# A five-layer graph-attention kernel: the turn between layers as one pipeline over seven node batches, and edge loads split 64 + 9

## The chip, the cores and the metric

One core of one Trainium2 chip runs the whole kernel in one launch. The metric is the device time of that core in microseconds (us); lower is better.

## The reference

3125 nodes with 64 features, 103125 edges sorted by destination (2 x 50000 drawn ones and one self loop for each node). First a relational layer, then five attention layers with two heads. Cut to what matters:

```python
h = relu(layernorm(x))
m = (einsum('ni,rio->rno', h, W0)[etype, src] + b0) * weight1     # relational layer
x = x + segment_sum(m, dst) + h @ loop_weight
h = relu(layernorm(x))
for l in range(5):                       # edges, and once more a self loop without edge features
    xt  = h @ W[l]                       # 64 -> 2 heads x 64
    x_j = xt[src] + edge_attr @ eW[l].T + eb[l];   x_i = xt[dst]
    alpha = leaky_relu(([x_i, x_j] * att[l]).sum(-1), 0.2)
    a = segment_softmax(alpha, dst)
    h = segment_sum(x_j * a, dst).mean(heads) + b[l]
    if l < 4: h = relu(h)
out = x + h
```

## The kernel before

Nodes stand in 25 blocks of 128; `NODE_BATCHES` groups them by four blocks into `SB` = 7 batches, the last with one block. Edges stand in 832 tiles of 128 slots, 8 tiles to a group, 104 groups (`NG`), walked as 4 turns (`NIT`) of 26 groups (`TURN`). Each engine has a program of its own; semaphores order them. `arrived` is, on TensorE, a semaphore wait followed by a tiny matmul (L841), and on GpSimd a wait followed by a tiny add (L512). `order.link` on VectorE is an instruction and a wait for it.

**Stage 1, edges.** Four arrays (dst, src, type, weight) are loaded from HBM with one row of 1408 edges (5632 bytes) per partition: 73 full rows in one DMA (L572) and a last short row of 341 edges in another (L573), all eight issued by SyncE after VectorE has filled the whole target with a blank value (L1081, L1082). SyncE then issues the loads of x and of small weights and the clearing of two DRAM tables (L584, L587). VectorE waits for all of them (`edges_in`), cuts indices apart (L1092), and builds one-hot masks; TensorE counts with them; from these come the slot positions (`pos`, L1202). GpSimd scatters the edges to their slots with 806 indirect DMAs (L516).

**Stage 2, relational layer.** GpSimd gathers 832 tiles of 128 rows (L546 into `area`), VectorE multiplies, TensorE adds up. VectorE also makes the one-hot arrays that later layers read back from DRAM.

**Stage 3, five attention layers.** In each:

1. *Turn.* From `hT_l` (features by nodes) TensorE makes the attention terms at_dst and at_src of all blocks (L985, 4 columns each), then turns `hT_l` back (L991), then makes `xt` (L1002, 128 columns). VectorE adds the bias and the leaky ReLU to the terms (L1429 to L1432), which releases GpSimd: 25 indirect DMAs (L559), one per block, write them to the first slot of each node in `fill_dram`. VectorE splits at_src into three bf16 parts (L1436 to L1441; before the last it waits for `slot_vals`, a load that ScalarE issues at L1661). ScalarE copies `xt` from PSUM (L1658) and stores it to the DRAM table `tab1` (L1665). It also copies the turned h (L1667) and splits it into three bf16 parts (L1675) with VectorE's subtractions between (L1444).
2. *Scores.* In 13 rounds of 8 groups SyncE loads one-hot arrays (L729, L732), TensorE multiplies (L1016), VectorE masks and reduces (L1452, L1458). Then VectorE's scans over `filled` (loaded back from `fill_dram`, L1683) give the softmax weights.
3. *Messages.* GpSimd gathers from `tab1` 7 of the 8 tiles of each group (L546 into `ring`, 728 tiles per layer); the eighth is made by TensorE from masks (L924, L936). VectorE weights them (L1556, L1560), TensorE adds up per node (L883).
4. *End of the layer.* VectorE copies the sums (L1569) and adds the self loops batch by batch (L1580 to L1583), TensorE transposes (L1060), ScalarE copies (L1716), TensorE multiplies with `w_out_l` (L1068, N = 512), VectorE applies the ReLU into `hT_l` (L1587). After the last layer TensorE multiplies all blocks with `w_out` (L1073) and VectorE adds x (L1590).

GpSimd's gathers wait for indices in `idx_stage`, which hold a whole turn of 26 groups. The wait is taken at a few groups only:

```python
GATES = {0: 1, 2: 3, 4: 7, 8: 12, 13: TURN - 1}
...
if j in GATES:
    arrived(staged, it * TURN + GATES[j] + 1)
```

VectorE raises `staged` as it finishes a group (L1566). So the gathers of a layer's first turn of 26 groups need nothing of this layer but `tab1_out`; those of the second turn need groups of the first done, and at group 13 all 26 of them.

Of the kernel before, what the change touches and what calls it, by code (L numbers as in the profile page):

```python
# [5 lines left out]
ALU = mybir.AluOpType  # L6
ACT = mybir.ActivationFunctionType
AX = mybir.AxisListType.X
F32 = mybir.dt.float32
# [28 lines left out]
NOWHERE = 8191  # L38
assert GE % BUF3 == 0 and GFULL == GE - 2 and 0 < PREST
# [51 lines left out]
XC = HEADS * D + 2 * HEADS  # L91
LB = 8
LH = LB // 2
PER_LAYER = 226 - 104 + 2
FILL_ROWS = SL // P // 16
SB = (NB + 3) // 4
HB = ((NB + 7) // 8, (NB + 3) // 8)
# [32 lines left out]
def build_gnn(nc, x, src, dst, edge_attr_16, edge_type_8, edge_weight1, L0_gnn_weight, L0_gnn_h_bias,  # L130
# [18 lines left out]
    with ExitStack() as ctx:  # L149
# [26 lines left out]
        w_layer = sb("w_layer", [D, HEADS * D])  # L176
# [63 lines left out]
        h_rows = mask_in_sb[:].rearrange("p k b e -> p (k b e)")[:, 0:4 * NB * D].bitcast(F32)  # L240
# [56 lines left out]
        with ExitStack() as zero:  # L297
# [7 lines left out]
            with ExitStack() as nodes:  # L305
                xt_sb = sb("xt_sb", [P, NB, HEADS * D], F32, nodes)
            filled = sb("filled", [P, GS, 4], F32, zero)

            with ExitStack() as stage:
                s_src = sb("s_src", [P, 2, HEADS, NB], F32, stage)  # L310
            with ExitStack() as stage:
                lo_hot_n = sb("lo_hot_n", [P, LB, GS], BF16, stage)
                hi_hot_n = sb("hi_hot_n", [P, LB, G * NB], BF16, stage)
# [3 lines left out]
            with ExitStack() as stage:  # L317
                onehot = sb("onehot", [P, 2, G, P], F32, stage)
                weighted = sb("weighted", [P, 2, G // 2, D], F32, stage)
                sums_in = sb("sums_in", [P, 2, G, ACC], F32, stage)  # L320
            with ExitStack() as stage:
                sums = sb("sums", [P, NB, ACC], F32, stage)
# [3 lines left out]
        scores, running, total = scores_all[:], run_total[:, 0], run_total[:, 1]  # L326

# [54 lines left out]
        at_done = sem("at_done")  # L382
# [14 lines left out]
        xt_copied = sem("xt_copied")  # L397
# [23 lines left out]
        h_turned = sem("h_turned")  # L421
        h_copied = sem("h_copied")
# [58 lines left out]
        att0 = bank(7, P, G, P)  # L481

# [5 lines left out]
        def _(pool):  # L488
# [66 lines left out]
            with order.loop(LAYERS, 2 + NIT * len(GATES)) as l:  # L555

                arrived(fill_ready, l + 1)
                for b in range(NB):
                    pool.indirect_dma_start(  # L559
                        fill_dram, bass.IndirectOffsetOnAxis(ap=start_row[:, b:b + 1], axis=0),  # L560
                        node_terms[:, b, :], None).then_inc(fill_out, 16)
                arrived(tab1_out, l * 16 + 16)
                with order.loop(NIT, len(GATES)) as i:
                    gather(tab1, ring_rows, (l + 1) * NIT + i, POOL_N, POOL_AT)

        @block.sync
        def _(sp):
            sp.wait_ge(edges_blank, 2)
            weight_rows = edge_t[:, 0, :, :].rearrange("g k e -> g (k e)")
            for rows, line in ((edge_i[:, 0, :], dst), (edge_i[:, 1, :], src), (edge_i[:, 2, :], edge_type_8),  # L570
                               (weight_rows, edge_weight1.rearrange("e o -> (e o)"))):
                sp.dma_start(rows[0:GFULL], line[0:GFULL * CE].rearrange("(g k) -> g k", k=CE)).then_inc(edges_in, 16)  # L572
                sp.dma_start(rows[GFULL:GFULL + 1, 0:EREST],  # L573
                             line[GFULL * CE:E].rearrange("(o k) -> o k", o=1)).then_inc(edges_in, 16)
# [171 lines left out]
        def _(pe):  # L746
# [151 lines left out]
            def add_up(l, i):  # L898
# [18 lines left out]
                for k in range(PE_TURN + 1):  # L917
# [10 lines left out]
                    if k > 0:  # L928
# [7 lines left out]
                        nc.tensor.matmul(pe_xt(k - 1), src_rowsT[:, (k - 1) % 2, :], w_layer[:],  # L936
# [42 lines left out]
            with pe.Fori(0, LAYERS) as l:  # L979

                layer_w = w_ext[:, bass.ds(l, 1), :].rearrange("i o c -> i (o c)")
                for n, (b0, nb) in enumerate(NODE_BATCHES):
                    arrived(hT_done, l * SB + n + 1, 4)
                    for b in range(b0, b0 + nb):
                        mm = nc.tensor.matmul(bank(4, P, 2 * HEADS, b * 2 * HEADS), hT_l[:, b * P:(b + 1) * P],  # L985
                                              layer_w[:, HEADS * D:XC], start=True, stop=True)
                mm.then_inc(at_done, 1)

                def turn_back(b, place):

                    return nc.tensor.transpose(place, hT_l[:, b * P:(b + 1) * P], ident[0:D, 0:D])  # L991

                for b in range(NB - 1):
                    mm = turn_back(b, bank(5 + b // 8, P, D, b % 8 * D))
                mm.then_inc(h_turned, 1)
                for n, (b0, nb) in enumerate(NODE_BATCHES):
                    if n >= 4:
                        arrived(xt_copied, l * SB + n - 3, n % 4)
                    if n == SB - 1:
                        turn_back(NB - 1, bank(n % 4, P, D, HEADS * D))  # L1000
                    for b in range(b0, b0 + nb):
                        mm = nc.tensor.matmul(bank(n % 4, P, HEADS * D, (b - b0) * HEADS * D), hT_l[:, b * P:(b + 1) * P],  # L1002
                                              layer_w[:, 0:HEADS * D], start=True, stop=True)
                    mm.then_inc(xt_done, 1)

                pe.wait_ge(h_copied, l * 2 + 2)
# [14 lines left out]
                pe.wait_ge(xt_copied, l * SB + SB)  # L1021
# [31 lines left out]
                for n in range(SB + 1):  # L1053
                    if n < SB:
                        b0, nb = NODE_BATCHES[n]
                        if n >= 2:
                            pe.wait_ge(sumsT_ready, l * SB + n - 1)
                        arrived(sums_full, l * SB + n + 1, 5 + n % 2)
                        for b in range(b0, b0 + nb):
                            mm = nc.tensor.transpose(bank(5 + n % 2, LOOP + 1, P, (b - b0) * P),  # L1060
                                                     sums[:, b, 0:LOOP + 1], ident[:])
                        mm.then_inc(sums_turned, 1)
                    if n > 0:
                        b0, nb = NODE_BATCHES[n - 1]
                        if n > 4:
                            pe.wait_ge(hT_done, (l + 1) * SB + n - 4)
                        arrived(sumsT_ready, l * SB + n, (n - 1) % 4)
                        nc.tensor.matmul(bank((n - 1) % 4, D, nb * P), w_out_l[:], sumsT[:, b0 * P:(b0 + nb) * P],  # L1068
                                         start=True, stop=True).then_inc(outT_done, 1)

            pe.wait_ge(hT_done, (LAYERS + 1) * SB)
            for b in range(NB):
                mm = nc.tensor.matmul(bank(b // 8, P, D, (b % 8) * D), sumsT[:, b * P:(b + 1) * P],  # L1073
                                      w_out[:, LAYERS - 1, :], start=True, stop=True)
# [668 lines left out]
```

## Time and profile before

| | us |
|---|---|
| median of 3 runs | 7586.49 (7581.89 to 7604.18) |
| profiled execution, its own time | 7586.65 |
| its span | 7584.8 |
| GpSimd busy in the span | 5362.1 (71%) |
| TensorE matmul busy | 4931.6 (65%) |
| VectorE busy | 4300.6 (57%) |

Busy time of an engine leaves out the gaps between its instructions. An indirect DMA on GpSimd is busy for 0.94 to 0.96 us and is followed by a gap of 0.30 us that counts as "issue". The chain of waits goes back from the last instruction and says what each step waited for.

### The profile page before, as it was taken

How to read it: one execution, taken by the hardware profiler on the slowest of the kernel's cores; microseconds unless marked ns; L12 is line 12 of the kernel's file. 1: busy time of each engine (PE TensorE's matmuls, PEld its weight loads, DVE VectorE, ACT ScalarE, POOL GpSimd, SP SyncE). 2: the span in 40 equal slices, each digit the busy share in tenths (PEclk: the TensorE clock that was granted, in tenths of full speed). 3: DMA queues.
4: the chain of work that ended last, by engine and by line, in shares of the span. 5: the costliest groups of instructions: out<-in, count | busy, mean ns of one | idle time of the engine just before them, and what ended most of it. 6: DMA issues, size and time to landing. Idle time of an engine off the chain costs nothing.

```text
span 7584.8 us, 142653 instructions
## 1 busy us (share of the span) xinstructions
PE 4931.6 (65%) x45048; PEld 4339.7 (57%) x45049; DVE 4300.6 (57%) x12175; ACT 556.7 (7%) x1778; POOL 5362.1 (71%) x5624
## 2 busy tenths in 40 slices
PE   2655555455444578676498774887675977649876
PEld 2544444344444468665487663776664866538765
DVE  6655554777666765335764348553367533486433
ACT  0000000000000011010011010110001110101100
POOL 0577776677775777775777757777667777577775
PEclk9655555555555789786798766997777987669877
DMA  3222233566665767556586546775574755558754
GB/s 83 47 69 70 69 75 90 151 207 199 186 190 170 240 185 235 163 172 184 159 243 189 169 128 199 222 223 170 146 235 145 239 174 171 152 171 241 212 164 119
DMA packets 839560, 1261.96 MB, mean 166 GB/s; under 512 B 382630, under 2 KB 493760, under 8 KB 837711
## 3 DMA queue, kind: packets, MB, share of 16 engines
q1 hardware_dynamic: 513982, 615.89, 27.0%
q0 software_dynamic: 172896, 274.67, 15.2%
q10 hardware_dynamic: 152185, 364.98, 14.1%
q8 instruction: 288, 4.72, 0.3%
q14 instruction: 209, 1.71, 0.1%
HBM read 1079.08 MB, written 175.91 MB: 165 GB/s over the span
## 4 chain that ended last, share of the span: by engine, by line
POOL 64%; issue 23%; PE 5%; DVE 4%; DMA 3%; SPq 1%; ACT 0%; POOLq 0%; DVEq 0%; ACTq 0%
POOL ring L546 42%; POOL area L546 10%; POOL slots L516 10%; DMA hi_hot_n<-hihot_dram 1%; POOL fill_dram L559 1%; PE ps L1068 1%; PE ps L985 1%; PE ps L883 1%; SPq L573 1%; DMA fill_dram<-empty_fill 1%; DVE sj_part L1458 0%; POOL gate L512 0%; PE ps L1016 0%; PE ps L924 0%; DMA ea_dram<-area 0%
## 5 line engine op out<-in xcount | busy, mean ns | idle before, releaser
L546 POOL DMA_INDIRECT ring<-tab,idx_stage x3640 | 3588.4, 986 | 1094.3 <-issue 1093.0
L883 PE MATMUL ps<-sums_in,onehot 128*128 128x100 f32 x8320 | 1364.0, 315 | 563.7 <-DVE sums_in L1560 563.7
L883 PEld LDWEIGHTS ps<-sums_in,onehot 128*128 128x128 f32 x8320 | 1177.2, 219 | 693.7 <-issue 612.2
L1556 DVE TENSOR_TENSOR ps<-ring,ps 128x256 f32<-128x256 f32 (+2 forms) x1560 | 531.1, 340 | 1729.7 <-DMA ring<-tab,idx_stage 1118.8
L924 PE MATMUL ps<-h_parts,mask_in_sb 128*128 128x192 bf16 x13000 | 1300.7, 263 | 37.0 <-issue 37.0
L924 PEld LDWEIGHTS ps<-h_parts,mask_in_sb 128*128 128x128 fp8e4 x13000 | 1177.2, 105 | 62.0 <-issue 44.2
L546 POOL DMA_INDIRECT area<-tab,idx_stage x832 | 800.7, 962 | 250.7 <-issue 249.8
L516 POOL DMA_INDIRECT slots<-payload,pos x806 | 796.4, 988 | 234.9 <-issue 223.3
L1016 PE MATMUL ps<-s_src,lo_hot_n 128*128 128x50 bf16 x12480 | 434.7, 197 | 251.8 <-DMA hi_hot_n<-hihot_dram 216.6
L1016 PEld LDWEIGHTS ps<-s_src,lo_hot_n 128*128 128x128 bf16 x12480 | 411.3, 105 | 275.0 <-DVE picked_n L1452 137.9
L883 PE MATMUL ps<-area 128*128 128x64 f32 x1664 | 381.2, 424 | 277.3 <-DVE area L1366 277.3
L883 PEld LDWEIGHTS ps<-area 128*128 128x128 f32 x1664 | 362.2, 330 | 299.0 <-issue 299.0
L1556 DVE TENSOR_TENSOR weighted<-ring,ps 128x256 f32<-128x256 f32 (+2 forms) x1560 | 505.9, 324 | 0.3
L841 PE MATMUL ps<-nothing 128*128 128x1 bf16 x819 | 148.8, 182 | 508.8 <-DVE ea_turned L1342 237.5
L1560 DVE TENSOR_TENSOR sums_in<-ps,weighted 128x256 f32<-128x256 f32 x1040 | 441.3, 424 | 35.5
L841 PEld LDWEIGHTS ps<-nothing 128*128 128x128 bf16 x819 | 104.2, 128 | 615.3 <-DVE ea_turned L1342 268.0
L512 POOL TENSOR_TENSOR gate<-gate 128x1 int32<-128x1 int32 x204 | 43.1, 211 | 547.5 <-DVE pos L1202 241.1
L1378 DVE TENSOR_SCALAR mask_sb<-src_in_sb,iota_blk 128x256 fp8e4<-128x256 uint16 x1300 | 407.8, 389 | 0.0
L791 PE MATMUL ps<-snap,lo_hotT 128*128 128x25 f32 x1650 | 366.7, 389 | 2.1
L791 PEld LDWEIGHTS ps<-snap,lo_hotT 128*128 128x128 f32 x1650 | 357.6, 331 | 8.4 <-DVE snap L1195 0.2
L1452 DVE TENSOR_TENSOR picked_n<-ps,hi_hot_n 128x400 f32<-128x400 f32 x520 | 271.2, 569 | 109.9 <-PE ps L1016 89.4
L1699 ACT CAST src_parts<-ps 128x192 bf16<-128x192 f32 x520 | 165.4, 318 | 1875.8 <-PE ps L924 1865.2
(303 smaller groups left out, 5370.2 us busy)
## 6 DMA issues: line engine op xcount, KB each, us to landing
onehot<-onehot_dram SPq DMA_DIRECT2D x520, 512.0 KB
mask_in_sb<-mask_dram ACTq DMA_DIRECT2D x460, 400.0 KB
lo_hot_n<-lohot_dram SPq DMA_DIRECT2D x260, 512.0 KB
ring<-tab,idx_stage POOLq DMA_INDIRECT x3640
onehot_dram<-area ACTq DMA_DIRECT2D x104, 512.0 KB
row_in<-rows_dram SPq DMA_DIRECT2D x75, 704.0 KB
mask_dram<-mask_sb ACTq DMA_DIRECT2D x52, 800.0 KB, 4.0
ea_in_sb<-ea_dram SPq DMA_DIRECT2D x624, 64.0 KB
```

Of the source, the lines that this page charges most:

```text
L516: pool.indirect_dma_start(slots, bass.IndirectOffsetOnAxis(ap=pos[0:rows, q, k:k + 1], axis=0), payload[0:rows, q, k * W_PAY:(k + 1) * W_P ...
L546: pool.indirect_dma_start(ring_rows[:, starts[j] + u, :], None, table, bass.IndirectOffsetOnAxis(ap=idx_stage[:, t:t + 1], axis=0),).then_ ...
L791: mm = nc.tensor.matmul(bank(3 + q, TE, NB, k * NB), lo_hotT[:, q, k, :], snap[:, q, k, :], start=True, stop=True)
L841: nc.tensor.matmul(bank(b, P, 1, BANK - 1), nothing16[:], nothing16[:, 0:1], start=True, stop=True)
L883: return nc.tensor.matmul(ps[:].rearrange("p k c -> p (k c)")[:, bass.ds(off, sums_in.shape[1])], onehot, sums_in, start=False, stop=True, ...
L924: mm = nc.tensor.matmul(pe_rows(k), mask_in_sb[:, k % MASKS, b, :], h_parts[:, :, b, :], start=(b == 0), stop=(b == NB - 1))
L1016: mm = nc.tensor.matmul(bank(4 + q % LH, P, HEADS * NB, u * HEADS * NB), lo_hot_n[:, q, u * P:(u + 1) * P], s_src3[:, k, :, :].rearrange(" ...
L1378: last = V.tensor_scalar(mask_sb[:, c, :, b, :], src_in_sb[:, c, :, :], iota_blk[:, b:b + 1], None, ALU.is_equal, saturate=False)
L1452: V.tensor_tensor(sj_picked[:, q % LH, :, :, :], bank(4 + q % LH, P, G * HEADS * NB).rearrange("p (u h b) -> p u h b", u=G, h=HEADS), hi_h ...
L1556: order.step(V.tensor_tensor(place, rows[:, :, head * D:(head + 1) * D], weights_ps[:, head, u0:u1].unsqueeze(2).to_broadcast([P, u1 - u0, ...
L1560: last = V.tensor_tensor(sums_in[:, q, half * (G // 2):(half + 1) * (G // 2), 0:D], first_head, weighted[:, half], ALU.add)
L1699: nc.scalar.copy(src_parts[:, k % 2, :], pe_rows(k)).then_inc(rows_split, 1)
```

## The change

* **Edge loads.** Rows 0 to 63 of each array are one DMA, rows 64 to 72 another, the short row a third. The first kind waits for nothing; the blank fill covers rows 64 to 74 only. dst and src are issued by SyncE, type and weight by ScalarE.
* **One product.** `w_now` holds xt's 128 columns, the 4 attention columns and a 64-column identity, 196 in all. One matmul per block gives xt, the terms and the turned h; two blocks share a PSUM bank (13 halves, banks 2, 3, 4, 7). ScalarE copies halves into `node_out`, of which `xt_rows`, `at_dst`, `at_src` and `h_rows` are views.
* **Pipeline.** Per batch: self loops, transpose, copy, update, ReLU, product, copy, terms; TensorE's step n does the transposes of batch n, the update of n - 1 and the product of n - 2.
* **Scatters by batch.** GpSimd waits for each of 7 batches (`fill_ready`) and scatters its blocks.
* **Last layer's end apart.** It multiplies with `w_out` by batch, without the update and the ReLU that it does not use.
* `slot_vals` is loaded at the start of `attend`, after the previous loop of copies.

```diff
+GEVEN = 64
+XN = XC + D
+HALVES = (NB + 1) // 2
+OUT_BANKS = (2, 3, 4, 7)
@@ gpsimd
-                arrived(fill_ready, l + 1)
-                for b in range(NB):
-                    pool.indirect_dma_start(
+                for n, (b0, nb) in enumerate(NODE_BATCHES):
+                    arrived(fill_ready, l * SB + n + 1)
+                    for b in range(b0, b0 + nb):
+                        pool.indirect_dma_start(
...
@@ sync
+            for rows, line in edge_lines[0:2]:
+                load_even_rows(sp, rows, line)
             sp.wait_ge(edges_blank, 2)
...
+            for rows, line in edge_lines[0:2]:
+                load_last_rows(sp, rows, line)
@@ tensor
+            def project(l, n):
+                b0, nb = NODE_BATCHES[n]
+                for m in range(2 * n, min(2 * n + 2, HALVES)):
+                    place = OUT_BANKS[m % 4]
+                    if m >= 4:
+                        pe.wait_ge(node_copied, l * HALVES + m - 3)
+                    arrived(hT_done, l * SB + n + 1, place)
+                    for b in range(2 * m, min(2 * m + 2, NB)):
+                        mm = nc.tensor.matmul(bank(place, P, XN, b % 2 * XN), hT_l[:, b * P:(b + 1) * P], w_now[:],
+                                              start=True, stop=True)
...
+            with pe.Fori(0, LAYERS - 1) as l:
+                attend(l)
+                for n in range(SB + 2):
                     if n < SB:
...
+                        turn_sums(l, n)
+                    if 1 <= n <= SB:
+                        update(l, n - 1)
+                    if n == 2:
+                        pe.wait_ge(w_now_in, l + 2)
+                    if n >= 2:
+                        project(l + 1, n - 2)
+            attend(LAYERS - 1)
+            for n in range(SB + 1):
+                if n < SB:
+                    turn_sums(LAYERS - 1, n)
+                if n > 0:
+                    b0, nb = NODE_BATCHES[n - 1]
+                    pe.wait_ge(sumsT_ready, (LAYERS - 1) * SB + n)
+                    for b in range(b0, b0 + nb):
+                        mm = nc.tensor.matmul(bank(b // 8, P, D, b % 8 * D), sumsT[:, b * P:(b + 1) * P],
+                                              w_out[:, LAYERS - 1, :], start=True, stop=True)
@@ vector
-            V.memset(edge_i[:], NOWHERE).then_inc(edges_blank, 1)
+            V.memset(edge_i[GEVEN:GE], NOWHERE).then_inc(edges_blank, 1)
...
+            with order.loop(LAYERS - 1, PER_LAYER + NIT * LOOP_STEPS) as l:
+                attend(l)
+                for n in range(3):
+                    add_loops(n)
+                for n in range(SB + 1):
+                    if n < SB:
+                        update(l, n)
+                    if n + 3 < SB:
+                        add_loops(n + 3)
+                    if n > 0:
+                        node_scores(l + 1, n - 1)
@@ scalar
+            def attend(l):
+
+                act.dma_start(slot_vals[:].rearrange("p h t -> p (h t)"),
+                              ce_dram[bass.ds(l, 1)].rearrange("o p c -> (o p) c")).then_inc(ce_in, 16)
+                act.wait_ge(node_copied, l * HALVES + HALVES)
+                act.dma_start(tab1.rearrange("(b p) c -> p b c", p=P), xt_rows).then_inc(tab1_out, 16)
                 nc.scalar.copy(w_out_l[:], w_out[:, bass.ds(l, 1), :].rearrange("k o c -> k (o c)"))
...
+            with order.loop(LAYERS - 1, 1) as l:
+                attend(l)
+                load_weights(l + 1)
+                for n in range(SB + 2):
+                    if n < SB:
+                        place_sums(l, n)
+                    if n >= 2:
+                        for m in range(2 * n - 4, min(2 * n - 2, HALVES)):
+                            place_nodes(l + 1, m)
```

## Rows read from the trace of the kernel before

**Rows 1.** The page's chain that ended last, share of the span by engine.

```profile
POOL 64%; issue 23%; PE 5%; DVE 4%; DMA 3%; SPq 1%; ACT 0%; POOLq 0%; DVEq 0%; ACTq 0%
```

**Rows 2.** GpSimd's waits, whole span: us in total, times, longest.

```profile
POOL gate L512 <- DVE pos L1202: 241.1, 2, 229.0
POOL gate L512 <- DVE node_terms L1432: 237.1, 5, 49.4
```

**Rows 3.** Timeline, first 120 us: start, us, engine, line.

```profile
5.52 1.23 DVE L1082 MEMSET edge_t<- 75x1408 f32 x1 [0.24 <-issue]
...
38.72 0.38 SPq L572 DMA_DIRECT2D edge_t<-in_edge_weight_dram  x1
...
72.42 0.89 DVE L1092 TENSOR_SCALAR part_i<-edge_i 75x1408 int32<-75x1408 int32 x1 [64.94 <-DMA edge_t<-in_edge_weight_dram]
...
75.84 34.09 SPq L587 DMA_DIRECT2D fill_dram<-empty_fill  x1
```

**Rows 4.** Busy time in stretches; last three columns granted clock, DMA share, GB/s.

```profile
22.00:38.00 16.00, 0.00 (x0) 0.00 (x0) 0.00 (x0) 0.00 (x0) 0.00 (x0) 1.00 0.06 26
...
4492.00:4509.00 17.00, 15.10 (x79) 14.10 (x79) 2.32 (x9) 0.26 (x1) 0.22 (x2) 0.50 0.02 4
...
4523.00:4560.00 37.00, 20.25 (x481) 19.44 (x481) 24.48 (x34) 6.11 (x6) 28.83 (x30) 0.59 0.95 243
```

**Rows 5.** DMA issues of the first 80 us: KB, us to landing (64 partitions each).

```profile
w_types<-in_L_gnn_weight_dram SPq DMA_DIRECT2D x1, 128.0 KB, 2.7
...
w_loop<-n_L_gnn_loop_weight_dram SPq DMA_DIRECT2D x1, 16.0 KB, 2.4
```

**Rows 6.** Timeline of the turn from the second to the third attention layer.

```profile
4468.25 2.76 DVE L1569 COPY sums<-ps 128x2500 f32<-128x2500 f32 x1 [3.83 <-PE ps L883]
...
4473.33 1.15 PE L1060 MATMUL ps<-ident,sums 128*99 128x128 f32 x4
...
4475.94 1.97 PE L1068 MATMUL ps<-ring,w_out_l 99*64 99x512 f32 x2
...
4508.97 1.00 POOL L559 DMA_INDIRECT fill_dram<-node_terms,start_row  x1 [0.48 <-issue]
...
4509.73 7.14 PE L1002 MATMUL ps<-w_ext,ring 64*128 x32
...
4516.31 0.19 DVE L1441 CAST s_src<-s_src 128x50 bf16<-128x50 f32 x1 [7.35 <-DMA slot_vals<-ce_dram]
...
4522.09 0.27 ACT L1658 COPY xt_sb<-ps 128x128 f32<-128x128 f32 x1 [0.36 <-PE ps L1002]
...
4522.39 0.39 ACTq L1665 DMA_DIRECT2D tab<-xt_sb  x1
...
4531.98 2.02 DVE L1452 TENSOR_TENSOR picked_n<-ps,hi_hot_n 128x400 f32<-128x400 f32 x4 [0.39 <-issue]
...
4543.03 0.98 POOL L546 DMA_INDIRECT ring<-tab,idx_stage  x1
```

**Rows 7.** DMA issues of that turn: KB, us to landing.

```profile
tab<-xt_sb ACTq DMA_DIRECT2D x1, 1600.0 KB, 10.9
...
slot_vals<-ce_dram ACTq DMA_DIRECT2D x1, 832.0 KB, 4.4
```

**Rows 8.** Third layer, second turn: VectorE's 26th `staged`, GpSimd's gate at group 13.

```profile
4895.20 0.16 DVE L1566 COPY idx_stage<-idx 128x8 int32 x1
...
4915.00 0.20 POOL L512 TENSOR_TENSOR gate<-gate 128x1 int32<-128x1 int32 x1
```

**Rows 9.** Timeline ahead of the first attention layer: last copies of `hT_l`, first gather.

```profile
2445.69 2.29 DVE L1389 COPY ring<-ps 64x512 f32<-64x512 f32 x4 [0.17 <-PE ps L976]
...
2494.03 0.98 POOL L546 DMA_INDIRECT ring<-tab,idx_stage  x1 [0.37 <-issue]
```

**Rows 10.** Timeline of the last layer's end.

```profile
7541.49 2.76 DVE L1569 COPY sums<-ps 128x2500 f32<-128x2500 f32 x1 [3.82 <-PE ps L883]
...
7566.78 10.93 PE L1073 MATMUL ps<-w_out,ring 99*128 99x64 f32 x50 [0.38 <-DVE ring L1587]
```

More of the change, by code:

```diff
@@ L978, in _ @@
             pe.wait_ge(hT_done, 2)
[L979 to L1003, printed above, removed]
-                    mm.then_inc(xt_done, 1)
-                pe.wait_ge(h_copied, l * 2 + 2)
@@ new lines, in turn_sums, with update @@
+            def turn_sums(l, n):
+                b0, nb = NODE_BATCHES[n]
+                if n >= 2:
+                    pe.wait_ge(sumsT_ready, l * SB + n - 1)
+                arrived(sums_full, l * SB + n + 1, 5 + n % 2)
+                for b in range(b0, b0 + nb):
+                    mm = nc.tensor.transpose(bank(5 + n % 2, LOOP + 1, P, (b - b0) * P),
+                                             sums[:, b, 0:LOOP + 1], ident[:])
+                mm.then_inc(sums_turned, 1)
+            def update(l, n):
+                b0, nb = NODE_BATCHES[n]
+                if n >= 2:
+                    pe.wait_ge(hT_done, (l + 1) * SB + n - 1)
+                arrived(sumsT_ready, l * SB + n + 1, n % 2)
+                nc.tensor.matmul(bank(n % 2, D, nb * P), w_out_l[:], sumsT[:, b0 * P:(b0 + nb) * P],
+                                 start=True, stop=True).then_inc(outT_done, 1)
@@ L1071, in _ @@
[L1071 to L1074, printed above, removed]
+            for n in range(SB):
+                if n == 0:
+                    pe.wait_ge(w_now_in, 1)
+                project(0, n)
+            with pe.Fori(0, LAYERS - 1) as l:
+                attend(l)
+                for n in range(SB + 2):
+                    if n < SB:
+                        turn_sums(l, n)
[3 more added lines that the diff above has]
+                        pe.wait_ge(w_now_in, l + 2)
+                    if n >= 2:
+                        project(l + 1, n - 2)
@@ new lines, in update @@
+            def update(l, n):
+                b0, nb = NODE_BATCHES[n]
+                dve.wait_ge(outT_done, l * SB + n + 1)
+                V.tensor_scalar(hT_l[:, b0 * P:(b0 + nb) * P], bank(n % 2, D, nb * P), 0.0, None,
+                                ALU.max).then_inc(hT_done, 1)
+            for n in range(SB):
+                node_scores(0, n)
+            with order.loop(LAYERS - 1, PER_LAYER + NIT * LOOP_STEPS) as l:
[9 more added lines that the diff above has]
+                        node_scores(l + 1, n - 1)
@@ L1589, in _ @@
+            attend(LAYERS - 1)
+            for n in range(SB):
+                add_loops(n)
             dve.wait_ge(pe_stage, LAST_DONE)
@@ L1594, in _ @@
         def _(act):
+            for rows, line in edge_lines[2:4]:
+                load_even_rows(act, rows, line)
+            act.wait_ge(edges_blank, 2)
+            for rows, line in edge_lines[2:4]:
+                load_last_rows(act, rows, line)
             order = Order(act, act_steps)
@@ L1674, in _ @@
                         act.wait_ge(h_residual, l * 2 + part)
[L1675 removed]
+                    cast = nc.scalar.copy(h_parts[:, part], h_rows)
                     if part < 2:
```

156 lines of the change are left out of this document (74 added, 82 removed).

## The prediction

> **What bounds the kernel now.** I read the chain of waits first. GpSimd holds 64% of it, and most of the 23% called issue are the 0.30 us gaps between its indirect DMAs [rows 1]. So a change elsewhere pays only where GpSimd stands still. Its list of waits has two large entries that this change touches [rows 2]: one of 229 us before the first scatter, and five, 237 us in all, before the first scatter of each attention layer (L559). Inside a layer's gathers it waits for nothing that matters. Then the timelines: the start [rows 3], a turn [rows 6], the second turn of gathers [rows 8], the last layer's end [rows 10].
>
> *Start.* The last of the edge loads is issued at 38.72 and VectorE goes on at 72.42 [rows 3]. Between, no engine works and the DMA engines are busy to 0.06 at 26 GB/s, one of sixteen [rows 4]. Other DMAs of 64 partitions don't look like that: 128 KB land 0.3 us later than 16 KB [rows 5], and at 26 GB/s those 112 KB more would take 4.4 us. So it is 73 rows that are slow, not the memory.
>
> *Turn.* With T for the start of the copy of the sums (4468.25), the first scatter is at T + 40.7, the last copy of xt ends at T + 54.1, the table store is issued at T + 54.1 and lands 10.9 later, at T + 65 [rows 6, 7], hidden behind the scatters: they end at T + 74, and the first gather is at T + 74.8 [rows 6]. T itself follows the last gather. A gather that starts earlier moves everything behind it, as long as no gate of the second turn closes. The tightest is at group 13: open at 4895.20, reached at 4915.00, a slack of 19.8 [rows 8]; the same difference in the five layers is 17.5 to 19.8.
>
> **The change part by part**
>
> *1. Edge loads.* The blank fill still ends at 5.52 + 1.23 = 6.75, since fewer partitions don't shorten a row [rows 3]. The 64-row loads are 4 x 360 KB = 1.44 MB; at the 243 GB/s of a busy stretch [rows 4] 6 us, from about 1, so they are done by 8. The 9-row loads (51 KB each) and the short rows are issued from 6.8, two queues in parallel, by about 8.5. No row shows a 9-partition DMA. Bounds: all four on one engine at 26 GB/s, 7.8 us and 2.4 of latency, which ends near 19; or spread, 2.4 after the issue, near 11. I take 13, nearer the spread, as the 64-row rows are. The Trainium skill's "DMA: Bandwidth & Descriptors", section "Why a DMA increments its semaphore by 16 and not by 1", says that an SP or ACT DMA uses the largest number of engines up to 16 that divides the slowest dimension: 73 gives 1, 64 gives 16, 9 gives 9; the 26 GB/s agree, and by it the end would be near 11. VectorE starts at 13 for 72.4: **-59** (-53 to -61). Behind it: x is issued on SyncE at about 9 instead of 53 and needed at 20. SyncE's clearing DMA still holds its queue 34 us [rows 3], now to about 47, and the row loads behind it are needed when the histogram ends, 214 before, 155 now. The scatters behind them are GpSimd's at its own pace, so all 59 arrive.
>
> *2. First projection.* The copies of `hT_l` end at 2447.98 and the first gather is at 2494.03 [rows 9]. With scatters by batch the first batch is ready some 4 us after those copies, near 2452. 25 scatters at 1.26 and 7 gates at 0.67 are 36: first gather near 2489, **-5** (-2 to -7). Products and table store, near 2478, lie under them.
>
> *3. Four turns.* TensorE sets the pace; its clock is at the lower level, 0.50 of 2.4 GHz, and it stays there though it is busy 15.1 of 17 us [rows 4]. One step is four transposes, 1.27 with the gate (1.15 [rows 6]); an update, 2.2 (1.97 and gates [rows 6]); and a product of four blocks. The product has no row. A block now costs 7.14 / 16 = 0.446 at 128 columns [rows 6], weight load and matmul alike; the 512-column update costs 1.97 for two instructions, so 196 columns cost 1.97 x 196 / 512 = 0.75 if columns set the time. Bounds 0.446 and 0.75; I take 0.72, as these are more than 128 columns, so 2.9 and two gates of 0.12: 3.1. A step is 6.6. The first product ends at T + 16, then five full steps and a short tail (updates and products of the last batches): T + 46.3 for the last, against T + 53.8 for xt now. Scatters start at T + 17.5, need 5.7 per batch, less than a step, and end at T + 49.5. Now the table store is late next: last copy T + 46.9, two DMA issues, 10.9 to land [rows 7]: T + 58.5, first gather T + 59. That is -15.8; a table load of ScalarE may come in before the store, so I take -15.2. VectorE's step (0.68 ReLU, 1.5 self loops, 0.7 terms) and ScalarE's two kinds of copies fit in 6.6.
>
> The score path doesn't gain with it. `slot_vals` is now loaded after the last copy: 4.4 to land [rows 7], ready at T + 51.5 against T + 48.2 (4516.5 [rows 6]): the one-hot loads start 3.3 later. But the split of h needs no turned copy any more, so VectorE reaches its first mask at T + 57 for T + 63.7 [rows 6]. As the DMA engines are at 0.95 there [rows 4], neither passes through whole, and 16 us of gathers more lie under the loads (at 64 KB per 1.25 us, 0.8 MB, 3 us). I take 0 for the weights, -5 to +6. Slack 17.5 to 19.8 less 15.2 leaves 2 to 4, so the gates just stay open: 4 x -15.2 = **-61**. If the product costs 0.446, the store is issued 6 earlier and the slack is the limit: 4 x -18.7 = -75. With the weights 6 late, 4 x -12.7 = -51.
>
> *4. Last end.* Now T = 7541.49, the products start at 7566.78 and take 10.93, 0.44 a block [rows 10]: T + 36.2. After: transposes 7.9 and products 10.9 on TensorE from T + 5, with small gates: T + 24.5. **-11.5** (-9 to -12).
>
> Nothing: the wider `w_now` copy (ScalarE idle before the first sums), strided views in the casts and subtractions (same element counts, outside GpSimd's path), the extra identity copy at the start (under the 11 us of loads), GpSimd's six more gates, already counted. Their cover gone, they would cost under 2 us a layer.
>
> **Sum.** -59 - 5 - 61 - 11.5 = -136.5 against the profiled execution's own 7586.65, which is 0.2 above the median of the runs: 7450.
>
> **Rivals**
>
> *A. The gate takes the turn's gain.* The weights come 10 or more later: one-hot loads later by 3.3, beside a table store and gathers. For: DMA share 0.95 [rows 4]. Against: the store starts 7 earlier too, so the same bytes are asked for 1 us sooner. A turn then gives 18.7 - 10 = 8.7: 7450 + 26 = 7476; at 15 late, 7496. Chance 0.15.
>
> *B. The edge loads stay slow*, as the four arrays share one limit whatever the rows. Against it are the two rows of 64 partitions [rows 5]. The Trainium skill, same page, section "Rules for kernel authors", says that spreading DMAs over SP and ACT brings no bandwidth. As a mechanism here: half of the loads on ScalarE's queue pay nothing, and the 1.44 MB at 26 GB/s take 55 us; the time would be 7505. Chance 0.06.
>
> *C. Slower.* The score path itself becomes so long that gate 13 closes far: start, first projection and end bring 75.5, so each of four turns must get 19 us longer, the weights 19 + 18.7 = 38 us later. It decides only from there, which would need a stall like a queue of SyncE held by the table store. At 45 late the time is 7450 + 61 + 4 x 26 = 7615. Chance 0.03.
>
> *D. The product runs at the weight load's pace*, or the score path comes early: -75 for the turns, 7436. Chance 0.12.
>
> The forecast as summed has 0.64. All but C are faster by over 0.3% (23 us, about what a measurement of this kernel can tell from no change): 0.96; same 0.01, slower 0.03. The range takes in D and the slack of the other steps below, 7432, and A with the late case above, 7500.
>
> **What would show it.** Step 1: L1092 near 13, first scatter near 173 instead of 232. Step 2: first gather of attention about 5 less apart from the copies of `hT_l`. Step 3: from the copy of the sums to the first gather 59 instead of 74.8, products at some 0.72 a block, no wait of GpSimd at the gates of the second turn, staged 26 before gate 13 by 2 to 4. Step 4: from the last copy of sums to TensorE's end 24.5. Wrong it would be by a wait of `ring` gathers for `idx_stage` (A), L1092 beyond 60 (B), or scatters that end after the table store.

## The result, and the profile after

The changed kernel took 7449.46 us (median of 4 runs, 7446.34 to 7454.63) beside 7587.7 for the kernel before on the same chip: a ratio of 0.9818, 95% interval 0.9806 to 0.9829. That is 138 us faster; 136.5 were forecast. The profiled execution took 7454.63, its span is 7452.8, which is 132.0 below the span before.

The page's chain that ended last, as in [rows 1]:

```profile
POOL 53%; issue 21%; PE 13%; DVE 7%; DMA 5%; SPq 1%; ACT 0%; DVEq 0%; POOLq 0%; ACTq 0%
```

GpSimd holds less of the chain and TensorE more. Little of that is at the ends of the layers: from each copy of the sums to 75 us behind it, and in the last end, the chain holds 177 us of TensorE's for 166 before. The rest lies inside the layers: in four of the five the chain now runs for some 117 us through TensorE's products with masks and sums (L946, L905) on the first turn of 26 groups, where it mostly ran through GpSimd's gathers: from 3690 to 3830, in the second layer, these two lines hold 36.6% and 35.8% of it. GpSimd's waits (us in total, times, longest), as in [rows 2]:

```profile
POOL gate L535 <- DVE pos L1237: 182.5, 2, 170.5
POOL gate L535 <- DVE node_terms L1467: 150.1, 21, 32.2
...
POOL gate L535 <- DMA tab<-node_out: 13.8, 4, 4.1
...
POOL ring L569 <- DVE idx_stage L1603: 2.7, 9, 0.3
...
POOL gate L535 <- DVE idx_stage L1603: 0.4, 1, 0.4
```

The first entry is 58.6 shorter, the start. The second was 237.1 in five waits and is 150.1 in 21. Two are new: the four turns now wait for the table store (13.8 in all), and one gate of a second turn waited 0.4 us for VectorE. That gate is the one on which rival A rests. The nine short waits of gathers for `idx_stage` were two in the kernel before:

```profile
POOL ring L546 <- DVE idx_stage L1566: 0.6, 2, 0.3
```

They cost next to nothing, but they are the places where the chain changes over: in the second turn of gathers GpSimd and VectorE's staging are now almost level.

*Start*, the timeline against [rows 3]:

```profile
0.76 0.60 SPq L497 DMA_DIRECT2D edge_i<-in_dst_dram  x1
...
5.51 1.23 DVE L1115 MEMSET edge_t<- 11x1408 f32 x1 [0.24 <-issue]
...
14.00 0.89 DVE L1127 TENSOR_SCALAR part_i<-edge_i 75x1408 int32<-75x1408 int32 x1 [6.07 <-DMA edge_t<-in_edge_weight_dram]
...
16.86 34.38 SPq L609 DMA_DIRECT2D fill_dram<-empty_fill  x1
...
173.76 1.14 POOL L539 DMA_INDIRECT slots<-payload,pos  x1 [0.17 <-POOL gate L535]
```

VectorE goes on at 14.00 instead of 72.42, and the first scatter of slots (232.20 before) comes at 173.76: 58.4 at both places. Nothing on the way took any of it, the 34 us of SyncE's clearing DMA neither.

*First projection*, against [rows 9]:

```profile
2394.69 1.50 DVE L1424 COPY ring<-ps 64x512 f32<-64x512 f32 x3 [0.30 <-PE ps L998]
...
2399.55 1.00 POOL L583 DMA_INDIRECT fill_dram<-node_terms,start_row  x1 [0.50 <-issue]
...
2434.48 0.98 POOL L569 DMA_INDIRECT ring<-tab,idx_stage  x1 [0.37 <-issue]
```

From the end of the copies (2396.19) to the first gather are 38.3 us, where [rows 9] give 2494.03 - 2447.98 = 46.1. Measured on GpSimd alone, from its last gather of the layer before to this one, it is 68.8 for 76.3: -7.5.

*A turn*, against [rows 6]; T is 4394.39:

```profile
4394.39 2.76 DVE L1606 COPY sums<-ps 128x2500 f32<-128x2500 f32 x1 [3.83 <-PE ps L905]
...
4411.59 1.97 PE L1032 MATMUL ps<-ring,w_out_l 99*64 99x512 f32 x2
...
4412.60 1.00 POOL L583 DMA_INDIRECT fill_dram<-node_terms,start_row  x1 [0.48 <-issue]
...
4413.60 1.67 PE L1011 MATMUL ps<-w_now,ring 64*128 64x196 f32 x4
...
4415.32 1.67 PE L1011 MATMUL ps<-w_now,ring 64*128 64x196 f32 x4
...
4420.08 1.67 PE L1011 MATMUL ps<-w_now,ring 64*128 64x196 f32 x4
...
4441.05 0.32 ACT L1728 COPY node_out<-ps 128x196 f32<-128x196 f32 x1 [0.58 <-PE ps L1011]
...
4441.79 0.16 DVE L1467 SCALAR_TENSOR_TENSOR node_terms<-loop_w 128x2 f32<-128x2 f32 x1
4441.97 1.04 ACTq L1743 DMA_DIRECT2D tab<-node_out  x1
...
4448.08 0.20 DVE L1473 CAST s_src<-node_out 128x50 bf16<-128x50 f32 x1 [6.13 <-issue]
...
4453.10 2.07 POOL L535 TENSOR_TENSOR gate<-gate 128x1 int32<-128x1 int32 x2 [4.10 <-DMA tab<-node_out]
4455.31 0.98 POOL L569 DMA_INDIRECT ring<-tab,idx_stage  x1
...
4457.11 0.58 DVE L1489 TENSOR_TENSOR picked_n<-ps,hi_hot_n 128x400 f32<-128x400 f32 x1 [2.13 <-PE ps L1046]
```

Read it as a relay, with T the start of the copy of the sums. Scatters start at T + 18.2 (before T + 40.7). A product of two blocks is 1.67 and the next follows 1.72 later; product to product of the next batch is 4420.08 - 4413.60 = 6.48, one step. The last copy ends at T + 47.0, the table store is issued at T + 47.6, and this time GpSimd stands before its gate until the store lands, 4.10 us. First gather T + 60.9, where it was T + 74.8. In the four turns it is 60.4, 60.9, 60.3 and 58.7. The DMAs of that turn (KB, us to landing), as in [rows 7]:

```profile
tab<-node_out ACTq DMA_DIRECT2D x1, 1600.0 KB, 11.0
...
slot_vals<-ce_dram ACTq DMA_DIRECT2D x1, 832.0 KB, 6.2
```

TensorE in the middle of that turn; the last three columns are granted clock, DMA share and GB/s:

```profile
4412.00:4425.00 13.00, 13.00 (x37) 7.46 (x36) 4.47 (x14) 3.16 (x7) 8.72 (x11) 0.50 0.02 2
```

It is busy all 13 us, and its clock is still at the lower level of 1.2 GHz, as in [rows 4].

*The gate at group 13*, second attention layer, second turn: the copy that releases it (L1603) and the gate (L535), as in [rows 8]:

```profile
3815.66 0.16 DVE L1603 COPY idx_stage<-idx 128x8 int32 x1
...
3815.98 0.19 POOL L535 TENSOR_TENSOR gate<-gate 128x1 int32<-128x1 int32 x1 [0.42 <-DVE idx_stage L1603]
```

Here the slack is gone: GpSimd waited 0.42. In the three layers behind it staging was 7.0, 6.7 and 2.4 us ahead. A second trace of the same kernel has 3.8, 4.8, 1.3 and 6.7 us in these four layers and no wait.

*Last end*, against [rows 10]:

```profile
7423.45 2.76 DVE L1606 COPY sums<-ps 128x2500 f32<-128x2500 f32 x1 [3.82 <-PE ps L905]
...
7443.46 2.23 PE L1106 MATMUL ps<-w_out,ring 99*128 99x64 f32 x10
7445.73 1.82 DVE L1650 TENSOR_TENSOR x_res<-x_res,ps 128x1600 f32<-128x1600 f32 x1 [8.98 <-PE ps L1106]
```

The products end at T + 22.2; from T to the end of the span are 29.35 us, where it was 43.31: -14.0.

The books of the two profiles: start -58.4, first projection -7.5, turns -58.4 (from one copy of the sums to the next, four times), last end -14.0 are -138.3. The spans differ by 132.0. The missing 6.3 lie between the first scatter of slots and the last gather of the relational layer, where nothing was changed: the scatters alone took 3.9 longer than before (1063.7 for 1059.8). That last gather was at 2365.7 in this execution and at 2355.0 to 2364.2 in eleven others that start alike. A profile is one execution; the medians, 138 apart, fit the four terms.

### The profile page after: what moved, and what is told of

Read it like the earlier page. It is cut to its first block, busy times and chain, and to the rows that moved or that the text cites. A ratio compares the mean times of both kernels' runs of the same rounds, so it can differ in the third digit from the quotient of the medians.

```text
span 7452.8 us, 142117 instructions
## 1 busy us (share of the span) xinstructions
PE 4856.8 (65%) x44667; PEld 4257.9 (57%) x44668; DVE 4308.4 (58%) x12259; ACT 560.5 (8%) x1797; POOL 5370.7 (72%) x5654
## 3 DMA queue, kind: packets, MB, share of 16 engines
q14 instruction: 210, 1.72, 0.1%
## 4 chain that ended last, share of the span: by engine, by line
POOL 53%; issue 21%; PE 13%; DVE 7%; DMA 5%; SPq 1%; ACT 0%; DVEq 0%; POOLq 0%; ACTq 0%
POOL ring L569 32%; POOL slots L539 11%; POOL area L569 10%; PE ps L905 4%; PE ps L946 3%; DMA hi_hot_n<-hihot_dram 3%; PE ps L1011 1%; PE ps L1046 1%; DVE sj_part L1495 1%; DVE picked_n L1489 1%; DVE run_total L1550 1%; PE ps L958 1%; PE ps L1032 1%; DMA fill_dram<-empty_fill 1%; PE ps L953 0%
## 5 line engine op out<-in xcount | busy, mean ns | idle before, releaser
L905 PE MATMUL ps<-sums_in,onehot 128*128 128x100 f32 x8320 | 1357.9, 314 | 556.7 <-DVE sums_in L1597 556.5
L905 PEld LDWEIGHTS ps<-sums_in,onehot 128*128 128x128 f32 x8320 | 1171.9, 218 | 686.9 <-issue 605.4
L946 PE MATMUL ps<-h_parts,mask_in_sb 128*128 128x192 bf16 x13000 | 1287.2, 262 | 0.0
L946 PEld LDWEIGHTS ps<-h_parts,mask_in_sb 128*128 128x128 fp8e4 x13000 | 1170.1, 105 | 18.2 <-issue 1.6
L905 PE MATMUL ps<-area 128*128 128x64 f32 x1664 | 380.8, 423 | 277.9 <-DVE area L1401 277.9
L905 PEld LDWEIGHTS ps<-area 128*128 128x128 f32 x1664 | 361.8, 329 | 299.7 <-issue 299.7
L863 PE MATMUL ps<-nothing 128*128 128x1 bf16 x827 | 150.1, 181 | 526.7 <-DVE ea_turned L1377 237.0
L535 POOL TENSOR_TENSOR gate<-gate 128x1 int32<-128x1 int32 x234 | 54.3, 232 | 418.7 <-DVE pos L1237 182.5
```

The costliest lines, as they stand in the source:

```text
L863: nc.tensor.matmul(bank(b, P, 1, BANK - 1), nothing16[:], nothing16[:, 0:1], start=True, stop=True)
L905: return nc.tensor.matmul(ps[:].rearrange("p k c -> p (k c)")[:, bass.ds(off, sums_in.shape[1])], onehot, sums_in, start=False, stop=True, ...
L946: mm = nc.tensor.matmul(pe_rows(k), mask_in_sb[:, k % MASKS, b, :], h_parts[:, :, b, :], start=(b == 0), stop=(b == NB - 1))
```

## The experiments

**The edge loads alone.** The kernel before, with only the new loads:

```
-sp.dma_start(rows[0:GFULL], line[0:GFULL * CE]...)              # 73 rows, 4 arrays, on sync
+load_even_rows(queue, rows, line)   # rows 0 to 63, before the blank fill, 2 arrays per queue
+load_last_rows(queue, rows, line)   # rows 64 to 72 and the short row, after it
```

> The kernel before with the edge loads split 64 + 9 on two queues and nothing else changed. My theory (73 rows go through one DMA engine, 64 rows through many): VectorE starts near 14 instead of 72.4 and everything behind it moves by 58, less what the scatter phase loses again (3 to 6 in the changed kernel's profile): 7587 - 52 to 59 = 7528 to 7535. Rival (the start is hidden by something else, the turns carry the gain): under 20.

Measured: 7527.11 us (7526.71 to 7527.94), ratio 0.9921 (0.9904 to 0.9938): -60.7 against 7587.8. First scatter at 173.9, turns 74.4 to 74.7 as before. That is a little more than the 52 to 59 that I expected. So this edit stands for 44% of the gain, and the terms add: the changed kernel is another 77.7 below this one, and its other three terms come to 79.9.

**Rows or queue?** In one kernel all 73 rows go in one DMA on the two queues, after the blank fill. In the other the 64 + 9 rows stay, all on SyncE.

```
-queue.dma_start(rows[GEVEN:GFULL], ...)          +queue.dma_start(rows[0:GFULL], ...)
```
```
-for rows, line in edge_lines[0:2]:   # sync      +for rows, line in edge_lines:   # sync
-for rows, line in edge_lines[2:4]:   # scalar
```

> The changed kernel with 73 rows in one DMA again, dst and src on SyncE and type and weight on ScalarE. Theory (the number of rows decides; a 73-row load goes through one DMA engine, the same one for both queues): VectorE starts near 72 again, 7450 + 58 = 7508. Rival (the queue was the limit): two queues halve it, a start near 40 and 7476.

> The changed kernel with the 64 + 9 loads all on SyncE. Theory: only issue time is added, VectorE starts at 14 to 17 instead of 14, 7450 to 7453. Rival (the second queue brought part of the gain): a start beyond 25.

73 rows on two queues took 7506.31, one execution, where 7508 was expected. Its timeline and DMA columns:

```profile
72.09 0.89 DVE L1124 TENSOR_SCALAR part_i<-edge_i 75x1408 int32<-75x1408 int32 x1 [64.27 <-DMA edge_t<-in_edge_weight_dram]
```
```profile
50.00:70.00 20.00, 0.00 (x0) 0.00 (x0) 0.00 (x0) 0.00 (x0) 0.00 (x0) 1.00 0.06 26
```

One queue with 64 + 9 rows took 7455.78, also one execution, on a chip on which the kernel before took 7594.47, 7 more than elsewhere; 7450 to 7453 was expected. VectorE goes on at

```profile
13.56 0.89 DVE L1127 TENSOR_SCALAR part_i<-edge_i 75x1408 int32<-75x1408 int32 x1 [5.63 <-DMA edge_t<-in_edge_weight_dram]
```

A second queue leaves 73 rows at 26 GB/s and one engine's share of 0.06; a single queue with 64 + 9 rows is as early as two. The rows decide. Not all of the 58 need be theirs: the 64-row loads don't wait for the blank fill and are issued at 0.76, the 73-row loads at 6.78 in both kernels that have them. No run has 64 + 9 rows behind the fill, so up to 6 of the 58 may come from that. The 26 GB/s are those of both queues together. The Trainium skill's "DMA: Bandwidth & Descriptors", section "Why a DMA increments its semaphore by 16 and not by 1", says that a DMA uses the largest number of engines up to 16 that divides its slowest dimension, which here are the rows; 73 then gives one of sixteen, and the share of 0.06 agrees.

**The product twice.**

```
-mm = nc.tensor.matmul(..., hT_l[:, b * P:(b + 1) * P], w_now[:], ...)
+for _ in range(2):
+    mm = nc.tensor.matmul(..., hT_l[:, b * P:(b + 1) * P], w_now[:], ...)
```

> The changed kernel with every product of 196 columns made twice into the same place; the output is the same. Theory (TensorE sets the pace of the turn): 25 x 0.80 = 20 more per turn, first gather near T + 80, and some 8 ahead of the first attention layer: 7450 + 88 = 7538. Rival (scatters or the DMA of the table set the pace, TensorE has room): under 20 in all.

7517.7 us (one execution). Two blocks, eight instructions where there were four:

```profile
4436.11 2.98 PE L1012 MATMUL ps<-w_now,ring 64*128 64x196 f32 x8
```

The first gathers moved to T + 76.6 to 77.3, by 16 to 18 us a turn for 25 more blocks. So TensorE does set the pace of a turn. But the added blocks cost (2.98 - 1.67) / 2 = 0.65 each, not 0.80: a group of two blocks is four instructions of 0.325 and some 0.35 of its own. I had doubled the fixed part too, which is some 12 of the 20 us by which the expectation was high. The other 7 are the first projection, where I expected 8 more and 1 came: there the scatters cover the products.

**Scatters not by batch.**

```
-for n, (b0, nb) in enumerate(NODE_BATCHES):
-    arrived(fill_ready, l * SB + n + 1)       # then the nb scatters of the batch
+arrived(fill_ready, l * SB + SB)             # then all 25
```

> The changed kernel, but GpSimd waits for the last batch of terms before its first scatter. Theory: the scatters then start at T + 48, end at T + 80, and the first gather is at T + 80 instead of T + 60: 4 x 20 and some 11 ahead of the first attention layer, 7450 + 90 = 7540. The turn would be longer than before the change (74.8). Rival (the pipeline itself brings the turn's gain, the table store sets its end): the first gather stays near T + 60, 7450.

7552.28 us (one execution), 103 more than the changed kernel.

```profile
4425.94 2.76 DVE L1605 COPY sums<-ps 128x2500 f32<-128x2500 f32 x1 [3.82 <-PE ps L904]
```
```profile
4474.35 1.00 POOL L582 DMA_INDIRECT fill_dram<-node_terms,start_row  x1 [0.48 <-issue]
...
4508.51 0.98 POOL L569 DMA_INDIRECT ring<-tab,idx_stage  x1
```

Scatters start at T + 48.4 and the first gather is at T + 82.6: 22 us later than with scatters by batch, and 8 later than in the kernel before, where the scores came ahead of the rest of the product. With the scatters held back, the fused product in its pipeline is a loss of 8 us a turn; it pays because the scatters of one batch run under the product of the next. The first projection gets 13.6 longer. 4 x 22.3 + 13.6 = 103 is the whole difference.

**The last end as before.**

```
-for b in range(b0, b0 + nb):          # products of a batch behind its transposes
+update(LAYERS - 1, n - 1)             # and the 25 products once all hT_l are done
```

> The changed kernel with the last layer's end as before: the update product and the ReLU that it doesn't use, and the products with w_out after them. Theory: the span from the copy of the last sums to the end of the products is 36.2 again instead of 22: 14 more, 7463. Rival (the end was never on the path): no change.

7461.3 us (one execution), and from T to the end 43.7 instead of 29.4: +14.3, the term alone. The time as a whole is 11.8 above the changed kernel, where 7463 was expected.

**Is the table store next?** The changed kernel once more, then with the store of the table in two (blocks 0 to 19 as soon as they are copied, then the last 5), then with `slot_vals` loaded behind the first batch too, then with the gates at groups 8 and 13 moved to 8 and 15.

```
-act.dma_start(tab1..., xt_rows).then_inc(tab1_out, 16)
+if m == FIRST // 2 - 1: store_nodes(0, FIRST)      # FIRST = 20, inside the batches
+store_nodes(FIRST, NB)
```
```
+if n == 0: load_scores(l + 1)                      # slot_vals <- ce_dram
```
```
-GATES = {0: 1, 2: 3, 4: 7, 8: 12, 13: TURN - 1}
+GATES = {0: 1, 2: 3, 4: 7, 8: 14, 15: TURN - 1}
```

> The changed kernel once more, for a second profile and a time beside the three that follow. Expected 7450, turns from the sums to the first gather of 60, and ahead of the first attention layer less lost than in the first profile (there the first sums came 9 later than in the run with the last end as before).

> The changed kernel with the store of the table in two DMAs: blocks 0 to 19 as soon as they are copied, the last five behind the last copy. Theory: the store is what the first gather waits for (T + 60), the scatters would let it start at T + 55.5; of these 4.7 per turn the gate at group 13 takes back what the weights are later, as VectorE's 26th staged is at T + 425 to 431 and the gate would be reached at T + 427: 8 to 19 in all, 7431 to 7442. Rival (the store isn't late, or small DMAs land no earlier): 0.

> As the one before, and slot_vals is loaded after the first copy of sums instead of after the last copy of nodes. Theory: the last part of at_src no longer waits for that load (6.2 us to land), the score path starts 4 to 5 earlier, and the gate opens in time: the whole 4.7 per turn, 7431. Rival (the score path is bound by the DMA of the one-hots, as the engines are full): the same time as without it.

> As the one before, and the gates moved from groups 8 and 13 to 8 and 15 (the one at 8 asks for 15 groups, the one at 15 for all 26). No instruction more. Theory: the last gate comes 17.5 later, so it never holds a gather; where the gate was the limit in the two before, this one gains it: 7430. Rival (no gate was holding): equal to the one before.

| kernel | us, median (range) | ratio to before | T to first gather, four turns | gathers of `ring`, busy |
|---|---|---|---|---|
| changed, again | 7451.48 (7447.02 to 7454.52) | 0.9821 (0.9807 to 0.9834) | 60.6, 60.9, 60.5, 59.0 | 3588.9 |
| store in two | 7441.54 (7440.49 to 7444.55) | 0.9808 (0.9795 to 0.9822) | 55.6, 55.4, 55.6, 58.1 | 3594.6 |
| and early `slot_vals` | 7440.14 (7439.15 to 7441.24) | 0.9806 (0.9792 to 0.9819) | 56.1, 56.1, 56.1, 57.4 | 3593.8 |
| and gates moved | 7440.76 (7439.59 to 7442.17) | 0.9806 (0.9793 to 0.982) | 56.1, 56.1, 56.1, 57.4 | 3592.6 |

The store was what a turn waited for: its last 320 KB land 6.5 us after the issue instead of 11.0. With the early load they land after 3.6, at T + 50.7; the scatters end at T + 55.5, so it is now GpSimd's own scatters that set the turn. In the kernel with the early load no gate of a second turn waits. In the third layer the copy (first line) is 3.5 us ahead of gate 13 (second):

```profile
4812.51 0.16 DVE L1604 COPY idx_stage<-idx 128x8 int32 x1
```
```profile
4816.00 0.21 POOL L536 TENSOR_TENSOR gate<-gate 128x1 int32<-128x1 int32 x1
```

So moving the gates changes nothing. For the store alone I had expected 8 to 19 us, and 10 came; for all of it some 20, and 11 came. The turns give 15.3 (the last one only 1.6); 5 of them go back in the gathers, which are busier by 4.9 us in all. First the changed kernel, again, then the one with the early load (3640 gathers, total, mean ns):

```profile
L569 POOL DMA_INDIRECT ring<-tab,idx_stage x3640 | 3588.9, 986 | 1095.1 <-issue 1091.3 <-DVE idx_stage L1603 3.4
```
```profile
L570 POOL DMA_INDIRECT ring<-tab,idx_stage x3640 | 3593.8, 987 | 1094.4 <-issue 1091.1 <-DVE idx_stage L1604 2.8
```

A normal gather is 0.96 us, but in three of the turns the first of them now falls beside VectorE's split of h and takes 2.57. One of them, in the kernel with the early load:

```profile
4442.78 1.82 DVE L1482 TENSOR_TENSOR node_out<-node_out,h_parts 128x1600 f32<-128x1600 f32 x1 [1.59 <-ACT h_parts L1760]
```
```profile
4442.89 2.57 POOL L570 DMA_INDIRECT ring<-tab,idx_stage  x1
```

3 x 1.6 = 4.8 is all of the 4.9, and the sum is right to a microsecond: 15.3 - 4.9 = 10.4 for 11.3. In the kernel before, the same subtraction met scatters instead: in each turn two of them, the ones that began while it ran, took some 2.0 us for 0.96. In the changed kernel it met gates. So what GpSimd begins while this subtraction runs is slow in every trace. That the subtraction is the cause is still my reading; no run took the split away.

**The gap before the cast.** In the changed kernel VectorE stands 6.13 us, named issue, between the last terms (L1467) and the first cast of `s_src` (L1473). It does so in the turns inside its loop over layers, not ahead of the first layer nor in the last turn, which are outside it. The loop is turned: the terms of the last batch move to its head.

```
-with order.loop(LAYERS - 1, ...) as l:
-    attend(l)
+with order.loop(LAYERS - 1, ...) as l:
+    node_scores(l, SB - 1)         # batch 7 of 7; batches 1 to 6 stay at the foot
+    attend(l)
```

> The changed kernel with VectorE's layer loop turned and nothing else. Theory (the jump costs 6.1 us on the score path): s_src ready and the first mask come 5 to 6 us earlier (T + 57 for T + 62.7), gate 13 gets 5 us of slack instead of 0.3 in the first turn of the layers, and as that gate only just held, the time is 7447 to 7451 against 7450. Rival (no jump): all of it stays. If the gate held more than the profile shows, the time falls by 4 us or more.

> This is the kernel with the store in two and the early slot_vals load, with VectorE's layer loop turned: the terms of the last batch stand at the loop's head (ahead of the loop for the first layer), so that the jump back falls while VectorE waits for the last copy, not between the terms and the split of the scores. Theory (the gap called issue, 6.1 us in the changed kernel and 3.5 us in this one, is the jump back to the start of a long loop): in the three turns that jump the terms of the last batch are followed by the first cast of s_src within 0.3 us, and the first mask comes 3 us earlier, T + 55.5 for T + 58.7; the staged copy of group 25 comes as much earlier. As no gate holds here, the time moves by less than 3 us: 7437 to 7442. Rival (the gap is something before the cast, a wait that the view doesn't name, or the cast's own operand): the gap stays at 3 us or more and so does the first mask.

On the changed kernel: 7446.32 us (7444.96 to 7451.24), ratio 0.9817 (0.9803 to 0.983), not to be told from the kernel without it, as 7447 to 7451 was expected. T is 4385.75:

```profile
4432.26 0.17 DVE L1467 SCALAR_TENSOR_TENSOR node_terms<-loop_w 128x8 f32<-128x8 f32 x1
4435.41 0.16 DVE L1464 TENSOR_TENSOR node_terms<-node_out,att_bias 128x2 f32<-128x2 f32 x1 [2.97 <-issue]
...
4435.87 0.20 DVE L1473 CAST s_src<-node_out 128x50 bf16<-128x50 f32 x1
...
4439.67 0.19 DVE L1478 CAST s_src<-s_src 128x50 bf16<-128x50 f32 x1 [2.86 <-DMA slot_vals<-ce_dram]
...
4448.68 0.57 DVE L1489 TENSOR_TENSOR picked_n<-ps,hi_hot_n 128x400 f32<-128x400 f32 x1 [3.42 <-PE ps L1046]
```

The gap went where the jump went, and the cast follows the terms at once: it is the loop's jump. But the rest of what I expected, a mask near T + 57 and 5 us of slack at gate 13, did not come. Behind the cast the `slot_vals` load was just as late (2.86 us of wait), and behind that the one-hot loads: first mask at T + 62.9 for T + 62.7. And in the second layer gate 13 held GpSimd, longer than in any other run:

```profile
3806.99 0.19 POOL L535 TENSOR_TENSOR gate<-gate 128x1 int32<-128x1 int32 x1 [2.42 <-DVE idx_stage L1603]
```

On the kernel with the early load the turned loop took 7438.15 (7435.29 to 7441.54), ratio 0.9804 (0.979 to 0.9817), the lowest median of all, but its range overlaps the others'. There the mask came at T + 58.2, 58.1 and 58.8 for 58.7, 59.5 and 58.7, not the 3 us earlier that I expected: its gap was 3.5 already, and at the new place it is 3.57 and uncovered. Two of the first gathers even came 1.6 and 1.7 us later.

Why is the gap 6.1 us in one kernel and 3.5 in another? The lengths fall into two groups. In the eight traces that issue `slot_vals` behind the last copy, with the loop not turned, the gap is 5.3 to 6.6 us; in the two with the early load it is 3.5 to 3.6. Between the kernel with the store in two (6.3 to 6.6) and the one with the early load, the place of that load is the only edit, so it is the load that makes the gap longer. In every gap a packet of the instruction queue q14 is moved, and VectorE goes on 1.6 to 1.7 us after it. In the changed kernel it stands between 4446.1 and 4446.6, 4.3 us after the terms. These are packets, MB and share of that stretch:

```profile
q14 instruction: 1, 0.01, 3.9%
```

With the early load it comes 1.7 us after the terms, and in the changed kernel with the loop turned, where the jump begins 0.4 us ahead of the issue of `slot_vals`, 1.0 us. So it looks as if the jump waits for code, and the code for the loads issued beside it; the order of these events is shown, that reason is my reading.

## Why the prediction was right, and which steps missed

*Start.* -58.4 for -59, VectorE at 14.00 for 13, between the bounds. The cause is shown by 73 rows on two queues (slow) and 64 + 9 rows on one (fast), but for the up to 6 us by which the loads are issued earlier; rival B falls with it. The nine-row loads end between the two bounds, nearer the spread.

*First projection.* -7.5 for -5, just past its bound of -7. Both terms were put too long: the first scatter 4 us behind the copies of `hT_l`, which was 3.4, and 36 for the scatters and gates, which was 34.9; I then rounded up by another.

*Turns.* -58.4 for -61. The mechanism was as stated: TensorE sets the pace, the store of the table is late next. The terms one by one:

- The product of a batch of four blocks: 3.4 (1.72 + 1.67) for 3.1. The step as a whole was 6.48 for 6.6, since I had put gates on top of transposes and update that they did not need. My bound of 0.75 was taken as if the 1.97 of the update were all columns; the doubled product shows 0.65 for the columns and the rest as a fixed part of each group.
- Last copy T + 47.0 for T + 46.9, store issued and landed at T + 58.6 for T + 58.5. To the gather I allowed 0.5, but two gates follow the landing, 2.07 us, 1.80 of it for the one that runs beside VectorE's split of h: T + 60.9 for T + 59. In the four turns the first gather is 60.4, 60.9, 60.3 and 58.7, so this is most of what the turns gave less. The 0.6 that I took off for a table load of ScalarE was not needed: the load came after the store.
- The scatters end at T + 54.6 for T + 49.5. I had a batch ready every 6.6, but those of the last batches come closer together than a batch's 5.7 of scatters, so they queue. It cost nothing, as the store lands later still.
- The score path, taken at 0 for the staging, is where the forecast of single times failed. First mask T + 62.7, I said T + 57. `slot_vals` landed in 6.2 us for the 4.4 of before, and the jump of VectorE's loop came bare: in the kernel before VectorE stood there anyway, waiting 13.94 us for TensorE. VectorE's 26th `staged` came 4.3 us later in one layer than before, and 1.4, 2.7 and 0.6 earlier in the others, so the 0 holds on average. The slack that was left is 0 (with 0.42 of wait), 7.0, 6.7 and 2.4 us instead of 2 to 4, and other traces of nearly the same kernel have a wait of 2.4 or none: that the gate cost so little was in part luck.

*Last end.* -14.0 for -11.5. The products run in the gaps of the transposes rather than behind them, T + 22.2 for T + 24.5; I had added the two and left small gates.

*The rivals.* A did not come, though its gate closed for 0.42 us in one layer, and for 2.4 in one with VectorE's loop turned; the kernels with the store in two reach it up to 3.4 us sooner, with no wait above 0.8. C would have needed 19 us a turn. D falls, as the product takes 0.85 a block and not 0.446, and the staging did not come early.

The errors are -2.5 on two terms, +2.6 on the turns and +0.6 at the start, and so partly cancel: the sum of 136.5 against 138 is better than its terms.

## What to carry to other kernels

Count the partitions of a large load before anything else: 73 rows cost 52 to 58 us that 64 + 9 rows don't. Where one engine's serial work, such as scatters, waits for a stage of another, hand it over by batch before you tune the stage; with the scatters held back, the pipelined product was a loss of 8 us a turn. When the engine that set the end is shortened, price the whole tail of the next one, its gates after a landing too, and look for what the old wait was hiding.

## What the runs showed of the hardware that was not expected

- A jump back to the head of VectorE's long loop over layers leaves it idle 3.0 to 6.6 us, shown as issue; the gap moves with the place of the jump. Loading `slot_vals` earlier cut it from 6.3 to 6.6 us to 3.5 to 3.6.
- An f32 matmul of 196 columns costs 0.325 us of TensorE at 1.2 GHz (two instructions a block), and a group of them between two gates 0.35 more.
- The same DMA of 832 KB landed in 6.2 us with the table store issued 0.4 us behind it, and in 4.4 in the kernel before, where it landed ahead of that store.
- An indirect DMA that GpSimd begins while VectorE subtracts two 128x1600 f32 arrays (1.83 us) takes 1.4 to 2.6 us for 0.96, in every kernel traced. Two that began within 0.03 us of the subtraction's start took the usual time.
- TensorE busy for all of a stretch of 13 us kept the lower clock (0.50), as it did at 15.1 of 17 us before.
